# A head's attention products read 32 rows of packed queries and keys, and the padded copies of the keys go

### What does this kernel compute?

```python
q, k, v = query @ Wq.T, key @ Wk.T, value @ Wv.T       # split in 16 heads
logits = jnp.einsum('bhqd,bhkd->bhqk', q, k) * scale
attn = jax.nn.softmax(logits, axis=-1)
out = jnp.einsum('bhqk,bhkd->bhqd', attn, v)
# layer 1 (l1x) and 3 (l3x): keys and values from the context
# layer 2 (l2x): one key of width 8, shared by all heads, from the context row that argmax chooses
# inside layer 2's expert layer (l2m): queries, keys and values all from the stage's own input
x = x + jnp.tanh(g_xattn[i]) * attention(_layernorm(x), ctx)
x = x + jnp.tanh(g_ffn[i]) * experts(_layernorm(x))
```

### What was edited?

The products of a head read the 32 rows of its block in `Qs`, `Qaug` and the packed keys `K`, instead of 128 rows with 96 zeros. `KZ`, its memset, its DMAs and its copies are gone. In l2x the chosen keys are copied once, 128 rows wide, by ScalarE into a tile of their own. In `scores_T` the two heads alternate, each into its own bank. l2m takes the order of the other attentions: `max_scores` of group 1 starts before the first `scores_T`, and only its projection of group 3 is later. `shifts` takes two operations instead of three.

```diff
-        attentions[0].place_keys(nc, sp)
...
-        attentions[2].place_keys(nc, sp)
-        sp.wait_ge(attentions[2].done, 1)
-        attentions[3].place_keys(nc, sp)
...
-    def group_keys(self, g):
-        return 0 if self.mqa else g
+    def head_keys(self, g, j):
+        return self.K[self.head(j), 0 if self.mqa else g, :]
...
     def max_scores(self, pe, g, js):
         nc, k = self.nc, self.k
         pe.wait_ge(self.s_prep, self.b_prep + g + 1)
-        if self.keys == "ctx" and g == 0 and js[0] == 0:
-            pe.wait_ge(self.s_place, self.PLACED)
-        if self.own and g in self.DMA_PLACES and js[0] == 0:
-            pe.wait_ge(self.s_places[g], 16 * HG)
+        if self.keys == "ctx":
+            pe.wait_ge(self.key_sems[2], g // 2 + 1)
...
-                ins = nc.tensor.matmul(k.ps[:, j % 2, t * N:(t + 1) * N], k.Qs[:, g, t * P:(t + 1) * P],
-                                       k.KZ[:, self.group_keys(g), j, :], start=True, stop=True)
+                ins = nc.tensor.matmul(k.ps[:, j % 2, t * N:(t + 1) * N], k.Qs[self.head(j), g, t * P:(t + 1) * P],
+                                       self.head_keys(g, j), start=True, stop=True)
...
-        for jj in range(2):
-            keys = k.KZ[:, self.group_keys(g), 2 * hc + jj, :]
-            for t in range(T):
-                ins = nc.tensor.matmul(k.ps[:, 2 + 2 * hc + jj, t * N:(t + 1) * N], keys[:, t * P:(t + 1) * P],
-                                       k.Qaug[:, g % 2, :], start=True, stop=True)
+        for t in range(T):
+            for j in (2 * hc, 2 * hc + 1):
+                ins = nc.tensor.matmul(k.ps[:, 2 + j, t * N:(t + 1) * N], self.head_keys(g, j)[:, t * P:(t + 1) * P],
+                                       k.Qaug[self.head(j), g % 2, :], start=True, stop=True)
...
             self.own_values(pe)
         else:
             self.proj(pe, 3)
-            self.max_scores(pe, 1, (0, 1))
+        self.max_scores(pe, 1, (0, 1))
...
-                if (1 if self.own else 0) < g < GROUPS - 1:
+                if 0 < g < GROUPS - 1:
                     self.max_scores(pe, g + 1, (2,))
             self.scores_T(pe, u)
-            if self.own and u < 4:
-                if u == 1:
-                    self.max_scores(pe, 1, range(HG))
-                    self.proj(pe, 3)
-                if u == 2:
-                    self.max_scores(pe, 2, (0, 1))
-                if u == 3:
-                    self.max_scores(pe, 2, (2, 3))
-                    self.weigh(pe, 0)
-                    self.max_scores(pe, 3, (0, 1))
-                continue
+            if self.own and u == 0:
+                self.proj(pe, 3)
...
-            if g not in self.DMA_PLACES:
-                k.dve_steps.link(dve, ins)
-            for j in range(0 if g in self.DMA_PLACES else HG):
-                ins = nc.vector.tensor_copy(k.KZ[self.head(j), g, j, :], self.K[self.head(j), g, :])
-        if self.mqa and g == 0:
-            for j in range(2, HG):
-                ins = nc.vector.tensor_copy(k.KZ[self.head(j), 0, j, :], self.chosen_keys[self.head(j), :])
...
-        full = k.small[:, 56:64].rearrange("p (t j) -> p t j", t=T)
-        for out in (full, nm[:, :, :, 0]):
-            ins = nc.vector.tensor_scalar(out, self.mx[:, g % 2, :, :], -1.0 / SHIFT, None, ALU.mult)
-        st.link(dve, ins)
-        nc.vector.tensor_tensor(nm[:, :, :, 1], full, nm[:, :, :, 0], ALU.subtract).then_inc(self.s_nm, 1)
+        mx = self.mx[:, g % 2, :, :]
+        st.link(dve, nc.vector.tensor_scalar(nm[:, :, :, 0], mx, -1.0 / SHIFT, None, ALU.mult))
+        nc.vector.scalar_tensor_tensor(nm[:, :, :, 1], mx, -1.0 / SHIFT, nm[:, :, :, 0], ALU.mult, ALU.subtract).then_inc(self.s_nm, 1)
...
-            elif g + 1 < GROUPS and not (g == 1 and self.own):
+            elif g + 1 < GROUPS:
                 self.maxima(dve, g + 1, (0,))
             self.shift_q(dve, g)
+            if g == 1 and self.own:
+                self.pack(dve, 3)
...
-            elif g == 1 and self.own:
-                self.pack(dve, 3)
-                self.maxima(dve, 2, range(HG))
...
-        for j in range(2):
-            nc.scalar.activation(k.KZ[self.head(j), 0, j, :], self.chosen_keys[self.head(j), :], ACT.Copy)
+        nc.scalar.activation(self.K[:, 0, :], self.chosen_keys, ACT.Copy)
```

More of the change, by code:

```diff
@@ L190, in need, with sync @@
         pe.wait_ge(self.s_lo, self.first[tag] + col // PIECE + 1)
-    def sync(self, nc, sp, attentions):
+    def sync(self, nc, sp):
         k, d = self.k, self.k.d
@@ L1016, in vector @@
         dve.wait_ge(self.s_hi, self.place + 1)
-        if a.after is not None:
-            dve.wait_ge(a.after.s_place, a.PLACED)
         for g, kk in self.groups:
@@ L1072 @@
 class Attention:
-    DMA_PLACES = (1, 2)
-    PLACED = 16 * NHEAD
     UNITS = 2 * GROUPS
     def __init__(self, nc, k, n, tag, ln, kd, dv, scale, w, K, V, in_sem, keys, bias=None, bias_v=None, done=None):
-        self.done, self.after, self.split = done, None, None
+        self.done, self.split = done, None
         self.nc, self.k, self.n, self.tag, self.ln, self.kd, self.dv, self.scale = nc, k, n, tag, ln, kd, dv, scale
@@ L1103, in __init__ @@
         if keys == "ctx":
-            self.key_sems = [k.sem(f"{tag}_keys_{n}") for n in ("projected", "hi", "packed", "placed")]
-            self.s_place = self.key_sems[3]
-            self.s_places = [self.s_place] * GROUPS
+            self.key_sems = [k.sem(f"{tag}_keys_{n}") for n in ("projected", "hi", "packed")]
         if self.own:
-            self.s_places = {g: k.sem(f"{tag}_keys_placed{g}") for g in self.DMA_PLACES}
             self.s_v, self.s_vc = [k.sem(f"{tag}_values{x}") for x in ("", "_copied")]
@@ L1656, in program @@
         k.ring = sb("ring", [P, RING, PIECE])
-        k.KZ, context_keys = sb("KZ", [P, GROUPS, HG, N], F16), sb("K", [P, GROUPS, N], F16)
+        context_keys, chosen_keys = sb("K", [P, GROUPS, N], F16), sb("K1", [P, 1, N], F16)
         k.Qaug, k.NM = sb("Qaug", [P, 2, N], F16), sb("NM", [P, 2, T, P], F16)
@@ L1688, in program @@
         att = [Attention(nc, k, 0, "l1x", 2, 8, 8, float(1 / np.sqrt(8.0)), w["l1x"], context_keys, V8, "l1x", "ctx"),
-               Attention(nc, k, 1, "l2x", 4, 8, 8, float(1 / np.sqrt(8.0)), w["l2x"], None, V1, "l2x", "chosen", done=k.sem("l2x_attn")),
+               Attention(nc, k, 1, "l2x", 4, 8, 8, float(1 / np.sqrt(8.0)), w["l2x"], chosen_keys, V1, "l2x", "chosen", done=k.sem("l2x_attn")),
                Attention(nc, k, 2, "l2m", 5, 4, 4, 0.5, w["l2m"], own_keys, V4, "l2m", "own", bias=w["l2m"]["bias"],
@@ L1693, in program @@
                          bias_v=w["l3x"]["bias_v"])]
-        att[3].after, att[0].split = att[0], 7
+        att[0].split = 7
         feed = [Feed(nc, k, "l1f", 3, 32, 4, "softmax_all", w["l1x"]["router"], w["l1x"]["router_b"], (ALU.max, 1e-12)),
@@ L1716, in _ @@
             def _(sp):
-                k.loads.sync(nc, sp, att)
+                k.loads.sync(nc, sp)
                 for t in range(T):
@@ L1754, in _ @@
                 pool.wait_ge(k.s_fill, 2)
-                nc.gpsimd.memset(k.Kc[:, :, :].rearrange("p t (j r) -> p (t j) r", r=BLK)[:, :, 0:2], SHIFT)
-                nc.gpsimd.memset(k.KZ[:, :, :, :].rearrange("p g j n -> p (g j n)").bitcast(F32), 0.0).then_inc(k.s_fill, 1)
+                nc.gpsimd.memset(k.Kc[:, :, :].rearrange("p t (j r) -> p (t j) r", r=BLK)[:, :, 0:2], SHIFT).then_inc(k.s_fill, 1)
                 for stage in stages:
```

### What did one profiled run look like?

One profiled execution on the slowest core, in us unless ns is written; L12 is line 12 of the kernel. 1 busy time (PEld: TensorE's weight loads), 2 busy tenths in 40 slices (PEclk: granted clock), 3 DMA queues, 4 the chain that ended last, 5 costly groups with the idle time before them and its releaser, 6 DMA issues.

```text
span 265.3 us, 4660 instructions; the slowest of 8 cores (262.4 to 265.3 us)
## 1 busy us (share of the span) xinstructions
PE 223.0 (84%) x1665; PEld 156.2 (59%) x1665; DVE 178.6 (67%) x561; ACT 155.7 (59%) x289; POOL 44.9 (17%) x66
## 2 busy tenths in 40 slices
PE   6789999987789999999875889867688798689983
PEld 2378599963345589999842444544344695244462
DVE  3657766995982778887876971276852535983596
ACT  3776798942587657579443366163466743656540
POOL 7000233530252033639500000000000000000000
PEclk9995999997999999999996799795999999999999
DMA  5999529920034002961000000000000100000000
GB/s 116 316 311 334 183 54 267 321 111 1 0 90 150 1 2 81 295 237 46 0 0 0 0 2 4 0 0 20 0 2 10 27 6 2 0 2 2 0 0 20
DMA packets 6959, 20.00 MB, mean 75 GB/s; under 512 B 1172, under 2 KB 3604, under 8 KB 6424
## 3 DMA queue, kind: packets, MB, share of 16 engines
q1 hardware_dynamic: 6936, 19.70, 24.1%
HBM read 18.91 MB, written 0.13 MB: 72 GB/s over the span
## 4 chain that ended last, share of the span: by engine, by line
PE 58%; DVE 28%; ACT 7%; issue 4%; DMA 2%; SPq 1%; DVEq 0%
PE ps L555 13%; DVE small L1359 8%; PE ps L812 8%; PE ps L1217 6%; PE ps L599 5%; PE ps L1203 5%; PE ps L1177 4%; DVE x L896 3%; PE ps L1152 3%; PE ps L104 2%; DMA consts<-in_consts 2%; PE ps L1226 2%; DVE P L884 1%; PE ps L116 1%; DVE Qs L1342 1%
## 5 line engine op out<-in xcount | busy, mean ns | idle before, releaser
L1359 DVE TENSOR_REDUCE small<-ps 128x2 f32<-128x512 f32 x64 | 41.4, 687 | 5.2 <-PE ps L1177 5.0
L1318 ACT ACTIVATE P<-ps 128x1024 f32<-128x1024 f32 x32 | 31.4, 1021 | 21.6 <-PE ps L1203 21.5
L812 PE MATMUL ps<-w_down,P 128*128 128x128 f32 x244 | 32.6, 278 | 4.2 <-DVE x L896 2.5
L1177 PE MATMUL ps<-KZ,Qs 128*128 128x256 f16 x128 | 25.3, 299 | 12.8 <-DVE small L1359 7.8
L555 PE MATMUL ps<-x_hi,w_hi 128*128 128x256 f16 x129 | 35.2, 273 | 0.4 <-ACT P L638 0.4
L896 DVE SCALAR_TENSOR_TENSOR x<-ps,G,x 128x128 f32<-128x128 f32 x96 | 29.2, 346 | 9.0 <-PE ps L812 7.9
L555 PE MATMUL ps<-x_lo,w_hi 128*128 128x256 f16 x129 | 35.2, 273 | 0.0
L555 PE MATMUL ps<-x_hi,w_lo 128*128 128x256 f16 x129 | 35.2, 273 | 0.0
L176 POOL TENSOR_TENSOR w_lo<-ring,w_hi 128x256 f16<-128x256 f32 (+2 forms) x22 | 27.3, 1258 | 44.3 <-DVE NM L1373 17.4
L812 PEld LDWEIGHTS ps<-w_down,P 128*128 128x128 f32 x244 | 29.5, 192 | 6.2 <-issue 5.7
L104 PE MATMUL ps<-NM 128*128 128x512 f16 x106 | 29.3, 408 | 3.0 <-POOL NM L1744 1.8
(11 more groups left out here) (273 smaller groups left out, 374.3 us busy)
## 6 DMA issues: line engine op xcount, KB each, us to landing
ring<-in_l1f_up SPq DMA_DIRECT2D x9, 512.0 KB, 5.3
w_down<-in_l1f_dn SPq DMA_DIRECT2D x1, 2304.0 KB, 17.2
ring<-in_l0f_up SPq DMA_DIRECT2D x4, 512.0 KB, 9.5
w_down<-in_l0f_dn SPq DMA_DIRECT2D x1, 2048.0 KB, 19.7
l0f_aux<-in_l0f_aux SPq DMA_DIRECT2D x1, 1108.0 KB, 14.2
w_down<-in_l2f_dn SPq DMA_DIRECT2D x1, 1024.0 KB, 8.3
ring<-in_l2f_up SPq DMA_DIRECT2D x2, 512.0 KB, 7.1
w_l2m<-in_l2m SPq DMA_DIRECT2D x1, 724.5 KB, 9.1
```

Of the source, the lines that this page charges most:

```text
L812: ins = nc.tensor.matmul(y[:, n * N + t * P:n * N + (t + 1) * P], h[:, i * N + t * P:i * N + (t + 1) * P], k.dn[self.tag][:, blk * P:(blk ...
L1177: ins = nc.tensor.matmul(k.ps[:, j % 2, t * N:(t + 1) * N], k.Qs[:, g, t * P:(t + 1) * P], k.KZ[:, self.group_keys(g), j, :], start=True, ...
L1318: nc.scalar.activation(k.P32[:, u % 4, :], s, ACT.Exp, scale=self.scale).then_inc(self.s_ex, 1)
L1359: nc.vector.tensor_reduce(self.mx[:, g % 2, :, j], k.ps[:, j % 2, :].rearrange("p (t n) -> p t n", t=T), X_AXIS, ALU.max).then_inc(self.s_ ...
```

### What were the times without the change?

| what | value |
|---|---|
| device time, median of 3 (lowest to highest) | 268.11 us (267.0 to 268.64) |
| the profiled execution: its own time, its span | 267.1 us, 265.3 us |
| PE, PEld, DVE, ACT busy | 84%, 59%, 67%, 59% |
| chain that ended last, by engine | PE 58%, DVE 28%, ACT 7%, issue 4% |
| DVE maxima (L1359): busy, idle before them | 41.4 us, 5.2 us, of it 5.0 for PE ps L1177 |
| ACT exponentials (L1318): busy, idle before them | 31.4 us, 21.6 us, of it 21.5 for PE ps L1203 |
| granted TensorE clock from 63 to 70, 70 to 87 us (l1x) | 0.76, 1.00 |
| 141 to 150, 150 to 160 us (l2x) | 0.62, 1.00 |
| 173 to 182, 182 to 192, 192 to 201 us (l2m) | 0.86, 0.79, 1.00 |
| 226 to 247 us (l3x) | 1.00 |

### Faster or slower?

New time over old: 1.0327, so slower.

The changed kernel takes 276.59 us (275.8 to 277.7), the kernel before on the same chip 267.92 us (267.0 to 268.64): a ratio of 1.0327, with an interval of 1.0254 to 1.0400. It is slower by 8.7 us where 8 us less was forecast.

The account below looks back on a forecast made before the run. A VectorE and TensorE loop was taken to set the end of the four attention stages; savings of 5 + 0.8 + 1.1 + 1.6 = 8.5 us gave 259.6 us, taken as 260.0 us, range 256.5 to 264.5 us.

Parts of the forecast that it names:

- The sum of the prediction: Four attention stages: savings of 5 + 0.8 + 1.1 + 1.6 = 8.5 us, giving 259.6 us, taken as 260.0 us.
- way to the other side: All four attentions: less active TensorE, clock falls to half, some 11 us lost, near 271 us; chance of slower 0.04.
- The third attention, 5 us saved: l2m: first packed to last shifted queries falls from 23.1 to about 17.7 us, without the 2.41 us DMA key wait.
- The second attention's copies, 0.8 us: l2x: one ScalarE copy beside the packing replaces two VectorE copies of 0.87 us before the first scores, saving 0.8 us.
- The shorter shifts, 1.1 us: Each of 16 shifts loses an operation: 1.3 us at most, about 1.1 us saved on the path.
- Overlap, 0.1 us a group: Score products of two heads alternating on different rows overlap: 0.1 us saved for each group, 1.6 us in all.

### Why was the prediction wrong?

**The main cause: products that fill 32 of the array's 128 rows no longer hold TensorE's clock up.** The changed kernel took 276.6 us; with its products made 128 rows tall and all else of the change kept, it took 263.9 us. So the rows cost 12.7 us, what overlap gave back included, and they turn a gain of 4.0 us (263.86 against 267.85 us) into a loss of 8.7 us. The other way round, 32 rows put into the kernel before, with its order and its padded keys, took 282.4 us, 14.5 us more than before. The mean granted clock stood at 0.947 to 0.968 before, at 0.823 to 0.857 with the change and at 0.939 to 0.980 with 128 rows. It has two levels, 1.2 and 2.4 GHz. In the last attention it stayed at 2.4 GHz on all eight cores before, and also where the changed kernel has products 128 rows tall. With 32 rows it fell to 1.2 GHz on all eight; on the slowest core that was at 239.7 us, when products of 32 rows had run since 234.5 us.

Products of different heads overlap when each fills 32 rows of its own, so that TensorE might have been done sooner and idled more. Two runs show that the clock falls without that. With the kernel before and 32 rows in the scores for the maxima alone, TensorE was busy 3.56 of 4.5 us before the clock fell, against 3.46 where it stayed full. With the change and 64 rows, two heads together, nothing overlaps (four products in 0.61 us at full clock, as with 128 rows), TensorE was busy 2.33 of 2.54 us, against 2.15 us with 128 rows, and the clock fell to half nevertheless. The Trainium skill ("TensorE: Matmul & The Clock Gate", section "What's actually happening") says that the gate is set by how busy TensorE has been. If busy is read as the busy share of the profile, these traces differ: the share was higher where the clock fell. Rows whose keys are zero count: the padded keys, 96 of 128 rows zero, held the clock as well as the 128 rows of data did (0.947 to 0.968 and 0.939 to 0.980).

**How a lower clock costs time here.** The 16 products that weigh the values of a group, which the change does not touch, went from 1.07 to 1.94 us, and the next scores stand behind them in TensorE's queue: VectorE's waits for its scores rose from 5.0 to 11.3 us. In the last attention the stretch from the start of the first packed queries to the start of the last shifted ones grew from 15.5 to 18.0 us. On the slowest core the experts after the third attention, also untouched, took about 21.4 instead of 20.0 us (208.6 to 230 us, 202 to 222 us before), at a mean clock of 0.84 instead of 1.00. Their clock was full at first and half from 212.4 to 219.2 us; why it fell there no run shows.

**The step that failed.** The sum of the prediction took TensorE's clock as unchanged: it put the loss by the clock at nothing, and it was 12.7 us. The prediction had named this outcome as its way to the other side: products with a quarter of the rows, done sooner, leave TensorE less active, the clock falls to half in all four attentions, and the kernel ends near 271 us. It gave 4% to slower, and named no reason why the clock should hold. The clock did fall in all four (on the slowest core means of 0.62, 0.73, 0.68 and 0.77, after 0.94, 0.90, 0.85 and 1.00 before). But its reason, that the products are done sooner, is not what the runs show: with 64 rows they were not, and the clock fell all the same. The price of some 11 us was not far from the 12.7 us measured; the kernel ended at 276.6 instead of near 271 us mainly because that price was set against 8.5 us of savings, of which 4.0 came with 128 rows.

**The terms of the sum, one by one.**
- *The third attention, 5 us saved: too large.* The stretch from the first packed queries to the end of the last shifted ones was forecast at 17.7 us, after 23.1 us before. With 128 rows, so near the old clock, it took 21.4 us: 1.7 us saved. The wait for keys placed by DMA (2.41 us) did go, but the projection of the fourth group now stands between the first transposed scores and the next scores for VectorE. In that run VectorE waited 1.65 us behind it, 0.72 us for the ScalarE step after it and 1.84 us behind the weighings of a group. These took 1.88 us, as the mean clock was 0.72 and 0.69 from 178 to 184 and from 184 to 189 us. The last attention, taken as the model, has neither the late projection nor, in that run, the low clock. The changed kernel itself took 22.0 us.
- *The second attention's copies, 0.8 us: right.* From the last product that chooses the keys to the first score product it went from 1.94 us (141.05 to 142.99) to 1.05 us (146.88 to 147.93).
- *The shorter shifts, 1.1 us: about half came, as far as is known.* With 128 rows the last attention, from the start of its first packed queries to the start of its last shifted ones, went from 15.48 to 15.33 us. That is 0.15 us where about 0.3 was counted for its four shifts; no run has the shifts alone.
- *Overlap, 0.1 us a group: the mechanism was right, and at full clock larger.* There four transposed products took 0.39 instead of 0.61 us. But the full clock lasted for only a few of them, and no run shows what overlap saved of the whole time. The Trainium skill ("TensorE: Matmul & The Clock Gate", section "Why this matters for your kernels") says that one product of 32 rows takes as long as one of 128, and that the gain is that several run at once. The 0.39 us for four agree with the second.
- *Sum.* Without the overlap 6.9 us were forecast (5 + 0.8 + 1.1); with 128 rows 4.0 us came.

**What stays open.** The runs show that 32 and 64 rows both let the clock fall, not how the chip weighs rows, nor whether it is their number that counts or that the array is used in parts. Other products of 128 rows put among those of 32, to hold the clock while keeping the overlap, were not tried.

### What carries over to other kernels?

Where TensorE works in short bursts between waits, and its clock already falls now and then, the rows that a product fills can be part of what holds it. Padding that looks like waste (96 of 128 rows zero) was worth 12.7 us in the new order and 14.5 us in the old, of 268 us. Before products are made less tall, look at the granted clock by stretches, and price all of TensorE's other products at half clock, above all those untouched by the change on which another engine waits.

### What did the runs show of the hardware?

- The granted clock followed the rows of the products, and not TensorE's busy share: 3.56 us busy of 4.5 us and then a fall, against 3.46 us and none. In the last attention it was 1.00 on all eight cores in both kernels with 128 rows, 0.63 to 0.76 with the change and 0.59 to 0.89 with 64 rows.
- A higher mean clock can go with a longer time. With the change at 64 rows the clocks were 0.851 to 0.885 on cores 0 to 3 and the kernel took 283.7 us; at 32 rows they were 0.823 to 0.857, and it took 276.6 us. At half clock four products of 64 rows took 1.03 us and four overlapping ones of 32 rows 0.61 us.
- Products of neighbouring heads on different blocks of 32 rows overlapped even in the order head, head, next head, next head: 0.61 us for four at half clock. Two heads in one block of 64 rows did not: 1.03 us.
